# One step instead of two in each path layer of a recurrent two-tower kernel, at other places

## What was changed

From the sixth step on a path layer covers one step (64 columns) and there are six places in every step, one for each layer, where two steps shared six before. Layers 1a and 2b of these steps are rectified by ScalarE in one activation; for 2b TensorE then adds the residual by a product with the identity. Layers 1b and 2a stay with VectorE.

```diff
+SINGLE = ((-3, AFTER_1B_A, "in"), (-3, AFTER_OUT_A, "1a"), (-2, AFTER_MOST_B, "1b"), (-2, AFTER_RES1_B, "2a"),
+          (-1, AFTER_MOST_A, "2b"), (-2, AFTER_2B_A, "x"))
+SINGLE_ON_SCALAR = ("1a", "2b")
...
 def path_plan():
...
-    for first in range(FIRST_STEPS, STEPS, PATH_STEPS):
+    for first in (FIRST_STEPS,):
         for step, place, layer in ((-5, AFTER_OUT_A, "in"), (-4, AFTER_2B_A, "1a"), (-3, AFTER_MOST_A, "1b"),
                                    (-2, AFTER_MOST_A, "2a"), (-2, AFTER_OUT_A, "2b"), (-1, AFTER_2B_A, "x")):
             what = (layer, first, PATH_STEPS)
             if what not in started and what not in FIRST_STEP:
                 plan[first + step, place].append(what)
+    for first in range(FIRST_STEPS + PATH_STEPS, STEPS):
+        for step, place, layer in SINGLE:
+            plan[first + step, place].append((layer, first, 1))
     return plan
...
-        on_scalar = [what for what in order if what[0] == "in" or what in ON_SCALAR]
+        on_scalar = [what for what in order if what[0] == "in" or what in ON_SCALAR
+                     or (what[0] in SINGLE_ON_SCALAR and what[1] >= FIRST_STEPS + PATH_STEPS)]
```

## The computation

```python
def _leaky(x):
    return jnp.where(x >= 0, x, NEG * x)

def _tower(x, w_in, b_in, blocks):
    h = _leaky(x @ w_in + b_in)
    for w1, b1, w2, b2 in blocks:
        h = _leaky(_leaky(h @ w1 + b1) @ w2 + b2 + h)
    return h
...
def step(prev_delta, xk):
    fk, k = xk
    d = jnp.where(k == 0, fk[:, DELTA_IDX], jax.lax.stop_gradient(prev_delta))
    fk = fk.at[:, DELTA_IDX].set(d)
    fe = _tower(fk[:, :N_FLAT], fw_in, fb_in, flat_blocks)
    pe = _tower(fk[:, N_FLAT:], pw_in, pb_in, path_blocks)
    h = _leaky(jnp.concatenate([fe, pe], axis=-1) @ cw1 + cb1)
    delta = jax.nn.sigmoid(h @ cw2 + cb2)[:, 0]
    return (delta, delta)
```

## Where the time went without the edit

| | |
|---|---|
| time, median of 3 runs | 507.14 us (506.75 to 507.81) |
| the profiled execution's own time | 507.62 us |
| span of the profiled core | 505.9 us |
| busy: TensorE products, weight loads | 501.3 us (99%), 476.8 us (94%) |
| busy: VectorE, ScalarE | 340.2 us (67%), 333.1 us (66%) |
| chain that ended last | TensorE 98% |
| VectorE waiting for ScalarE's sigma | 108.4 us, 253 times |
| granted TensorE clock | 0.999 of full speed |

### Its profile

The page is one execution under the profiler, slowest core; times in us unless marked ns, Lnnn a source line. Parts: engine busy times, 40 slices in busy tenths (PEclk is TensorE's granted clock), DMA queues, the critical chain, the costliest instruction groups (busy, mean ns, idle before and its releaser), DMA issues.

```text
span 505.9 us, 31431 instructions; the slowest of 8 cores (504.4 to 505.9 us)
## 1 busy us (share of the span) xinstructions
PE 501.3 (99%) x13836; PEld 476.8 (94%) x13836; DVE 340.2 (67%) x1417; ACT 333.1 (66%) x1732; POOL 12.0 (2%) x19
## 2 busy tenths in 40 slices
PE   8999999999999999999999999999999999999997
PEld 6999999999999999999999999999999999999997
DVE  5766667767667666677676676666666766766662
ACT  3666666666666666666666666666666666666665
POOL 8100000000000000000000000000000000000000
PEclk9999999999999999999999999999999999999999
DMA  2000000000000000000000000000000000000000
GB/s 61 12 4 3 5 4 10 5 3 4 5 5 4 10 5 4 5 5 3 4 5 11 4 3 5 4 4 5 9 4 6 4 4 4 4 4 5 5 3 3
DMA packets 1311, 3.19 MB, mean 6 GB/s; under 512 B 356, under 2 KB 1093, under 8 KB 1173
## 3 DMA queue, kind: packets, MB, share of 16 engines
q1 hardware_dynamic: 1030, 1.19, 0.9%
q10 hardware_dynamic: 146, 0.01, 0.0%
HBM read 1.16 MB, written 0.03 MB: 2 GB/s over the span
## 4 chain that ended last, share of the span: by engine, by line
PE 98%; DMA 1%; ACT 0%; issue 0%; SPq 0%; DVE 0%; ACTq 0%
PE ps_path L493 19%; PE ps_1a L493 17%; PE ps_2b L493 15%; PE ps_head L493 13%; PE ps_2a L493 13%; PE ps_1b L493 12%; PE ps_out L493 10%; DMA hidden_w<-hidden 1%; ACT res L293 0%; SPq L226 0%; SPq L225 0%; PE ps_path L521 0%; DVE in_w L400 0%; PE ps_path L522 0%; ACT l_head L293 0%
## 5 line engine op out<-in xcount | busy, mean ns | idle before, releaser
L437 DVE TENSOR_TENSOR most_in<-sigma,minus_ring 128x32 f32<-128x32 f32 x254 | 48.9, 193 | 108.4 <-ACT sigma L325 108.4
L293 ACT ACTIVATE l_1a<-ps_1a 128x32 f32<-128x32 f32 (+1 forms) x255 | 50.3, 197 | 46.2 <-PE ps_1a L493 40.2
L493 PE MATMUL ps_1b<-l_1a,hidden_w 128*64 128x32 f32 (+1 forms) x1020 | 77.4, 231 | 0.0
L493 PE MATMUL ps_2a<-res,hidden_w 128*64 128x32 f32 (+1 forms) x1020 | 76.8, 230 | 0.2
L493 PE MATMUL ps_2b<-res,identity 128*64 128x32 f32 (+1 forms) x1020 | 73.5, 223 | 0.0
L493 PE MATMUL ps_out<-l_head,sized_w 128*64 128x32 f32 (+1 forms) x1020 | 72.8, 222 | 0.3 <-ACT l_head L293 0.3
L493 PE MATMUL ps_1a<-sigma,sized_w 128*64 128x32 f32 x1016 | 72.4, 221 | 0.0
L293 ACT ACTIVATE res<-ps_1b 128x32 f32<-128x32 f32 (+1 forms) x255 | 50.3, 197 | 33.5 <-PE ps_1b L493 23.4
L493 PE MATMUL ps_1a<-most_in,sized_w 128*64 128x32 f32 x1016 | 72.2, 221 | 0.0
L493 PE MATMUL ps_head<-res,hidden_w 128*64 128x32 f32 (+1 forms) x1020 | 70.7, 218 | 0.2
L442 DVE SCALAR_TENSOR_TENSOR f_in<-most_in,pos_size,rest_in 128x32 f32<-128x32 f32 x254 | 64.0, 252 | 9.0
(11 more groups left out here) (115 smaller groups left out, 1197.8 us busy)
## 6 DMA issues: line engine op xcount, KB each, us to landing
hidden_w<-hidden SPq DMA_DIRECT2D x5, 128.0 KB, 3.6
x_all<-x SPq DMA_DIRECT2D x4, 78.0 KB
x_all<-x SPq DMA_DIRECT2D x2, 32.0 KB, 2.6
x_all<-x SPq DMA_DIRECT2D x1, 52.0 KB
out<-delta SPq DMA_DIRECT2D x3, 8.0 KB
in_w<-inputs SPq DMA_DIRECT2D x1, 32.0 KB, 1.6
x_all<-x SPq DMA_DIRECT2D x1, 26.0 KB
columns_sb<-columns ACTq DMA_DIRECT2D x1, 6.0 KB, 1.8
```

The source lines that it names most:

```text
L293: return act.activation(dst, src, ACT.Prelu, bias=0.0, scale=1.0, alpha=NEG)
L437: dve.tensor_tensor(half(most_in, which), of, half(ring(minus_ring, k), which), ALU.max)\
L493: last = pe.matmul(dst[at:at + TILE, :], w[:, at:at + TILE], src, start=start, stop=True, skip_group_check=True)
```

## On the chip

The kernel now needs 5.9% more time.

The kernel takes 537.07 us (median of 4 runs, 536.91 to 537.73) against 507.45 us, a ratio of 1.059 (95% interval 1.0575 to 1.0607): 29.6 us slower. The granted clock is 0.998 to 1.000 of full speed on every core of every run, as before.

What follows compares the result with a forecast made beforehand. Stream A's recurrence through TensorE and ScalarE was taken to set the step: two overfilled gaps cost 0.16 us, less 0.03 us coming back, so 0.13 us over some 122 steps, 16 us, giving 523 us, range 510 to 531.

Steps and rivals of the forecast that it cites:

- What bounds: Whole step: stream A's six layers, alternating between TensorE and ScalarE, set its length; other products only fill TensorE's waits.
- path products in A's full gaps: A's 1b to 2a filled to 0.69 us, head to output likewise, against 0.61 us each: 0.16 us per step.
- 0.03 us to come back in the stages between: Stages between the two overfilled gaps: 0.03 of the 0.16 us lost per step regained, leaving 0.13 us.
- The other way out: Shortened places behind 2b and output, 0.12 us each, hold A: 0.08 us gained per step, 497 us; chance of faster 0.08.
- The amount: TensorE and ScalarE, each step: 2b's identity product adds 0.12 us, but places matter; ScalarE's new activations should fit idle time.
- to lose work by the prediction: VectorE: it loses work through the change; no size given.

## Looking back

### Why the prediction was wrong in size

The prediction said slower, at 523 us, and the kernel took 537.07 us, above the range's end of 531 us. The main mechanism held; the sum was too small. The distances below are from the start of the weight load of one of stream A's layers to that of the next.

- **What bounds.** It said that stream A's recurrence sets a step and that other products matter only where they hold A up. This held in the main. Of the four distances that got no more columns of path products than before, three stayed within 0.01 us (sigma to 1b, 2b to head, output to sigma), though two of them lost half of a 128-column product; the fourth is the failed step below. Moving two layers, "in" and 2a, to where A waits for ScalarE, with the same products and activations, took the kernel from 537.1 to 525.9 us.
- **The main cause is path products in A's full gaps:** steps of 4.07 instead of 3.86 us, 122 times, which is 25.6 of the 29.5 us by which the profiled span grew. Predicted was 0.08 us between A's layers 1b and 2a, where "in" and 1b were put, and 0.08 us between head and output, where 2a was put. Measured: 0.61 to 0.69 us in both, and A's result lies ready for 0.13 to 0.14 us before its next product loads, where it was 0.05 us. Moving "in" alone behind A's layer 2b brought the first back to 0.61 us, moving 2a alone there the second to 0.63 us, at 532.3 us in all, and doubling one 64-column product between head and output of the old kernel cost 0.09 us there and 12.3 us in all.
- **The step that failed: "0.03 us to come back in the stages between".** Nothing came back; 0.05 us more were lost, 0.21 us per step instead of 0.13. Of these 0.03 us are from 2a to 2b, 0.60 to 0.63 us. No product is added there, and A doesn't stand in line: 2b loads 0.05 us behind l_2a's end, as before. But 2a's four weight loads, now directly behind a path product, take 0.23 instead of 0.20 us, and l_2a starts 0.38 instead of 0.36 us behind the first of them. With "in" alone moved away, 2a no longer loads directly behind, and it was 0.36 and 0.61 us again. With all path layers at other places, where "in" stands elsewhere but a path product again loads directly ahead of 2a, it was 0.38 and 0.64 us: so it goes with the product just ahead. Why a product takes longer there no run shows. The remaining 0.02 us are differences of some 0.01 us in other distances. So 122 steps make 25.6 us, not 16.
- **Not in the sum: 3.9 us of the 29.5 us,** in steps longer than 4.07 us. In six of them, 2.4 us together, TensorE pauses without a wait on another engine.
- **The other way out**, that the shortened places hold A and the kernel gets faster, fell: 2b to head and output to sigma didn't shorten by more than 0.01 us.
- **The amount.** Between sigma and 1b two 64-column products took the place of one of 128, and the distance stayed at 0.83 to 0.84 us; with 2b rectified by VectorE, which takes one of the two (its identity product) away, it was 0.83 us. ScalarE's 47 us more cost A at most 0.01 us: with "in" alone moved away, with the same activations, 1b to 2a took 0.61 us as before.
- **VectorE** was to lose work by the prediction; its busy time rose from 340.2 to 353.7 us. That cost A nothing that shows in the change: the chain that ended last is 98% TensorE, as before.
- **What was not weighed: the two PSUM banks.** In the change itself no path product waits for a bank. In four other plans one did: with 2b rectified by VectorE at the change's place the kernel took 593.0 us, because VectorE reads the bank only behind the flat input, and layer 1b's product waits 0.33 us in a step of its trace. Moving "in" alone made the kernel slower, 545.8 us, because 2a's product then waited for x's bank, 0.20 us per step between head and output. In all four the waiting product loads 0.11 us behind the end of the read. The Trainium skill's page "PSUM — Partial Sum Buffer", in the section on bank collisions, says that two engines mustn't access one bank within the same partition at the same time. In these kernels a path product waits for the read of the product before it in its bank, whose sums it also overwrites, so no run here shows what a collision would do.

### What to carry to other kernels

Where a recurrence goes back and forth between two engines, write down for each gap of the critical stream what already fills it, at the distance from one weight load to the next, not at the busy share: a product is free until the gap is full, and afterwards costs what doesn't fit, here 0.09 us of a product of 0.12 us, and 0.02 us more where the critical layer then loads directly behind it. A layer's place also fixes when its PSUM bank comes free: with two banks used in turn, the place of the reader in its own engine's order sets it, so a plan of places has to be read through all three engines. Don't credit time coming back between stages unless the rows show a wait that gets shorter.

### What the runs showed of the hardware

TensorE paused without any wait in the trace in the plan after (on core 0 six times, 1.7 us in all between 30 and 500 us), even between the tiles of one product:

```profile
130.44 0.19 PEld L503 LDWEIGHTS ps_out<-l_head,sized_w 128*64 128x64 f32 x2
130.83 0.19 PEld L503 LDWEIGHTS ps_out<-l_head,sized_w 128*64 128x64 f32 x2 [0.21 <-issue]
```

So it did with layer 2a moved (up to 3.0 us on a core) and with "in" and 2a moved (0.0 to 3.2 us), never in the kernel before nor with one of its products doubled. With "in" alone moved, which has as many instructions as the change but 4.18 us steps, two cores show one pause of 0.2 us each and six none. But pauses of up to 1.0 us also stand in the plan with all path layers at other places, again with as many instructions, whose steps take 4.44 us, and with 2b on VectorE, 4.56 us; the waits of path products, most of which are for a PSUM bank, aren't counted in these two plans. So neither the number of instructions nor how many TensorE takes in per microsecond decides alone. The instruction queue's packets, in the pages before and after (packets, MB, share of 16 engines):

```profile
q8 instruction: 109, 1.79, 1.4%
```

```profile
q8 instruction: 126, 2.06, 1.6%
```

2.06 MB in 126 packets is 16.3 KB each. Over TensorE's products and weight loads it is 65 bytes an instruction, before (27,672) and after (31,576), so this queue seems to carry TensorE's own instructions. The Trainium skill's page "Runtime: NRT & Kernel Launch", section on instruction fetch, says that an engine's instructions are refilled in blocks of 16 KiB and that this is mostly hidden; the packet size agrees.

The traces tie the pauses to these packets. Counted in this way, the five plans that pause on most cores have 158 pauses over 0.15 us on their eight cores, and each ends 2.2 to 3.3 us behind the start of such a packet, while the packets come every 4.0 to 4.7 us (median of a plan). The place in stream A's step differs meanwhile: 0.8 to 1.3 us behind the load of A's sigma share in the change, 1.7 to 2.4 us with all path layers at other places. So the pauses go with instruction packets; why only a few packets bring one, and none in the kernel before, where they come every 4.5 us, stays open.
